# Single-row transfers by SyncE and ScalarE for one chunk in 18 batches of each layer of a graph network kernel

## The diff under test

In 18 batches of each layer (rounds 1 to 9, r = 3 and r = 1) GpSimd gathers 31 chunks. The rows of chunk 31 (`WIDE_C`) are fetched by 128 DMAs of one row each, into a new tile `wide` with two halves. For each such batch SyncE loads the list of the 128 source nodes into `regs_wide`, reads it in groups of up to 16 into registers, and issues for each register a DMA from that row of the table to one partition of `wide`. In the attention layers SyncE issues the rows of both kinds of batches, in four portions in each batch (`wide_part`): 55 rows in batches with r = 0 to 3 and 36 in r = 4, 256 in a round. In the last layer SyncE issues those for r = 3, four behind each step's loads in the batches r = 4, 0, 1, 2, and ScalarE those for r = 1, four behind each step's `rows` in r = 2, 3, 4, 0. Each row counts 16 on a semaphore of its own half and layer. In an attention batch VectorE waits for all 128 rows and copies them into `G[:, r, 31]` ahead of `logits`; in the last layer TensorE turns them straight from `wide`. SyncE also waits for the stores of the first table at the end of `first_loads`.

```diff
+WIDE_C = CB - 1
+WIDE_R = (3, 1)
+WIDE_N = 9
...
+        def wide_at(l, b, r, it):
+            return r in WIDE_R and (not isinstance(b, int) or 1 <= it <= WIDE_N)
...
+            def wide_load(l, b, r, it):
+                k = WIDE_R.index(r)
+                sp.dma_start(regs_wide[0:1, k, :], d_wide[bass.ds(b, 1), :]).then_inc(wide_idx, 16)
+
+            def wide_rows(l, r, it, lo, hi):
...
+                if lo == 0:
+                    sp.wait_ge(wide_idx, wide_listed(l, r, it))
...
+                        sp.wait_ge(*n_free(l, r, it))
...
+                for p in range(lo, hi, 16):
+                    n = min(16, hi - p)
+                    for j, at in enumerate(registers(regs_wide[0:1, k, p:p + n])):
+                        sp.dma_start(wide[p + j:p + j + 1, k, 0:width], to[bass.ds(at, 1), :]).then_inc(sem_in, 16)
...
+                if l == 2:
+                    steps = {4: ((a, soon, 0, 32),), 0: ((a, late, 32, 64),), 1: ((a, late, 64, 96),), 2: ((a, late, 96, P),), 3: ()}[r]
+                else:
+                    steps = {0: ((a, late, 0, 55),), 1: ((a, late, 55, 110),), 2: ((a, late, 110, P), (c, soon, 0, 37)),
+                             3: ((c, soon, 37, 92),), 4: ((c, soon, 92, P),)}[r]
...
                         drel_load(l, b + 4, 2)
+                    wide_part(l, b, r, it, 0, 4)
...
                     sel_load(l, b + 2, (r + 2) % RING, it + (r + 2) // RING)
+                    wide_part(l, b, r, it, 1, 4)
...
                         mask_load(l, b + 2, (r + 2) % RING, it + (r + 2) // RING)
+                    wide_part(l, b, r, it, 2, 4)
...
                         drel_load(l, b + RING, 0)
+                    wide_part(l, b, r, it, 3, 4)
...
                         step_load(b, st_)
+                        wide_part(l, b, r, it, st_, NS)
...
-                    for c in range(chunks_of(b)):
+                    for c in range(WIDE_C if wide_at(l, b, r, it) else chunks_of(b)):
...
+                        from_wide = s * SC + j == WIDE_C and wide_at(l, b, r, it)
+                        frm = wide[:, WIDE_R.index(r), 0:HID] if from_wide else G[:, r, s * SC + j, 0:HID]
...
+                    for j, node in enumerate(registers(regs_wide[0:1, 1, first:first + 4])):
+                        act.dma_start(wide[first + j:first + j + 1, 1, 0:HID], ztable[bass.ds(node, 1), :]).then_inc(sem_in, 16)
...
                             rows(b - 1, pr, NS - 1)
+                        wide_rows(r, it, s)
...
+                    if wide_at(l, b, r, it):
+                        dve.wait_ge(*wide_landed(l, r, it))
...
+                        vec.tensor_copy(G[:, r, WIDE_C, 0:TW], wide[:, WIDE_R.index(r), :]).then_inc(wide_used, 1)
```

More of the change, by code:

```diff
@@ L62 @@
 EPS = 1.0e-5
+assert all(0 < r < RING and RING * WIDE_N + r < LAST_B for r in WIDE_R)
 assert KB * P == NCH and KB <= KQ and HEADS * CB == P and NH * 2 == NT
@@ L112, in columns, with gnn_program @@
     return slice(at, at + widths[name])
-def gnn_program(nc, x, xt, dst_rows, dst_ends, dst_last, d_idx, d_ew, first, rest, out):
+def gnn_program(nc, x, xt, dst_rows, dst_ends, dst_last, d_idx, d_wide, d_ew, first, rest, out):
     with ExitStack() as ctx:
@@ new lines, in n_free, with wide_part @@
+            def n_free(l, r, it):
+                if l < 2:
+                    n = l * 2 * WIDE_N + 2 * (it - 1) + (1 if r == WIDE_R[1] else 2) - 2
+                    return (wide_used, x_groups(7) + n) if due(n) else None
+                if isinstance(it, int) and it == 1:
+                    return (wide_used, x_groups(7) + 4 * WIDE_N)
+                return (v_turned, NS * (RING * (it - 1) + r + 1))
+            def wide_part(l, b, r, it, j, parts):
+                a, c = WIDE_R
+                late, soon = it, it + 1
+                if l == 2:
[3 more added lines that the diff above has]
+                             3: ((c, soon, 37, 92),), 4: ((c, soon, 92, P),)}[r]
+                for w, at, lo, hi in steps:
+                    if isinstance(at, int) and not 1 <= at <= WIDE_N:
+                        continue
+                    first, last = lo + (hi - lo) * j // parts, lo + (hi - lo) * (j + 1) // parts
+                    if last > first:
+                        wide_rows(l, w, at, first, last)
+                if j == parts - 1 and r in (1, 4 if l < 2 else 3):
+                    w, at = (c, soon) if r == 1 else (a, soon)
+                    if not isinstance(at, int) or 1 <= at <= WIDE_N:
+                        wide_load(l, RING * at + w, w, at)
@@ L502, in first_loads @@
                     sel_load(0, u, u, 0)
+                for n in range(4):
+                    sp.wait_ge(stored[n], 16 * (NG // 4 + (1 if n == 0 else 0)))
             def gat_loads(l):
@@ L983, in turn_v @@
                     if s % 2 == 0:
[L984 to L985 removed]
+                        pe.wait_ge(pieces[r][s // 2], piece_landed(b, r, it, s // 2))
                         pe.nop(nofuse=True)
@@ L1277, in rows, with registers, wide_rows @@
                                    ACT.Copy).then_inc(r_made, 1)
+                def registers(v):
+                    _, values = nc.values_load_multi_w_load_instructions(
+                        v, engines=[ENG.Activation], min_val=0, max_val=N_NODES - 1, bass_reorder=False,
+                        skip_runtime_bounds_check_because="the source of an edge is a node")
+                    return values
+                def wide_rows(r, it, s):
+                    w = WIDE_R[1]
+                    at = it + 1 if r > w else it
+                    if r == w or (isinstance(at, int) and not 1 <= at <= WIDE_N):
+                        return
+                    sem_in, _ = wide_landed(l, w, at)
+                    first = 32 * (r - w - 1 if r > w else 3) + 4 * s
+                    if first == 0:
+                        act.wait_ge(wide_idx, wide_listed(l, w, at))
+                        act.nop(nofuse=True)
+                        if isinstance(at, int) and at == 1:
+                            act.wait_ge(wide_used, x_groups(7) + 4 * WIDE_N)
+                        else:
+                            act.wait_ge(v_turned, NS * (RING * (at - 1) + w + 1))
+                        act.nop(nofuse=True)
+                    for j, node in enumerate(registers(regs_wide[0:1, 1, first:first + 4])):
+                        act.dma_start(wide[first + j:first + j + 1, 1, 0:HID], ztable[bass.ds(node, 1), :]).then_inc(sem_in, 16)
                 def body(b, r, it):
```

49 lines of the change are left out of this document (45 added, 4 removed).

## What the kernel has to compute

```python
def gat_conv(x, edge_index, W, att_src, att_dst, bias):
    h = (x @ W).reshape(N, HEADS, HEAD_DIM)
    e = a_src[src] + a_dst[dst]; e = jnp.where(e > 0, e, NEG_SLOPE * e)
    ex = jnp.exp(e - segment_max(e, dst)[dst])
    alpha = ex / (segment_sum(ex, dst)[dst] + 1e-16)
    return segment_sum(h[src] * alpha[:, :, None], dst).reshape(N, HIDDEN) + bias
...
msgs = z[edge_dst] @ Wd + z[edge_src] @ Ws + edge_weight[:, None] * ww[None, :] + bm
agg = jax.ops.segment_max(msgs, edge_dst, num_segments=n)
```

## Baseline

| | us |
|---|---|
| median of 3 runs | 6815.23 (6813.4 to 6815.98) |
| the profiled execution | 6814.9 |
| its span, first to last instruction | 6812.9 |
| TensorE busy | 5081.2 (75%) |
| GpSimd busy | 4934.2 (72%) |
| ScalarE busy | 4639.4 (68%) |
| VectorE busy | 4110.6 (60%) |

### Its profile

How to read it: one execution, slowest core, us unless ns; L and a number is a source line. 1 busy time by engine, 2 the same in 40 slices (tenths; PEclk the granted TensorE clock), 3 DMA queues, 4 the chain that set the end, 5 groups by cost and what they waited for, 6 DMA issues and landing times.

```text
span 6812.9 us, 133017 instructions
## 1 busy us (share of the span) xinstructions
PE 5081.2 (75%) x24591; PEld 4770.6 (70%) x24591; DVE 4110.6 (60%) x11908; ACT 4639.4 (68%) x10625; POOL 4934.2 (72%) x5211
## 2 busy tenths in 40 slices
PE   7988888888887898888888888755555556555557
PEld 6988888888886788888887888744554545455455
DVE  4655555555556465555555555665666666666667
ACT  4877777777776687777777777674555555555558
POOL 6777777777775777777777777557777777777772
PEclk6555555555555655555555555567788888888889
DMA  7333333333332433333333333265556665665564
GB/s 208 94 87 87 91 89 86 90 90 88 86 91 53 129 91 89 90 88 87 91 90 87 87 92 89 63 187 160 170 163 166 180 169 163 171 178 167 162 184 137
DMA packets 719455, 812.61 MB, mean 119 GB/s; under 512 B 170824, under 2 KB 532626, under 8 KB 718466
## 3 DMA queue, kind: packets, MB, share of 16 engines
q1 hardware_dynamic: 558482, 468.06, 23.6%
q0 software_dynamic: 159968, 334.75, 21.3%
q10 hardware_dynamic: 144, 0.14, 0.0%
HBM read 753.61 MB, written 48.89 MB: 118 GB/s over the span
## 4 chain that ended last, share of the span: by engine, by line
PE 22%; POOL 14%; issue 10%; DVE 10%; DMA 6%; DVEq 2%; ACT 1%; SPq 1%; POOLq 0%; ACTq 0%
POOL G L737 14%; PE bA L848 8%; PE bS L883 7%; DVE acc L1503 4%; DMA st<-d_neg 3%; PE bE L883 2%; DVE bA L1738 2%; PE bM L883 2%; DMA G<-ztable,idx 2%; DMA G<-table,idx 2%; DVE ch L1744 1%; PE bA L758 1%; DVEq L1503 1%; DVE G L1570 1%; DVEq L1360 1%
## 5 line engine op out<-in xcount | busy, mean ns | idle before, releaser
L737 POOL DMA_INDIRECT G<-table,idx x3322 | 3139.0, 945 | 1031.3 <-issue 914.5
L883 PE MATMUL bS<-G,S 128*128 x8816 | 2031.9, 390 | 363.0 <-DVE acc L1503 222.2
L883 PEld LDWEIGHTS bS<-G,S 128*128 128x128 f32 x8816 | 1750.1, 280 | 481.3 <-issue 473.3
L737 POOL DMA_INDIRECT G<-ztable,idx x1661 | 1567.2, 944 | 522.2 <-issue 471.5
L1145 ACT ACTIVATE S<-iota_row,nd 128x128 f32<-128x128 f32 x5904 | 1864.3, 387 | 82.0 <-issue 33.8
L848 PEld LDWEIGHTS bA<-adst,st 128*128 128x128 f32 x7872 | 1796.5, 333 | 117.5 <-issue 113.9
L848 PE MATMUL bA<-adst,st 128*128 x7872 | 1696.3, 340 | 83.7 <-issue 73.4
L1503 DVE TENSOR_TENSOR acc<-acc,bS 128x136 f32 (+1 forms) x4408 | 1279.4, 290 | 569.8 <-DVE acc L1503 91.4
L1149 ACT ACTIVATE S<-S,one_col 128x512 f32<-128x512 f32 x1476 | 1065.3, 722 | 47.9
L1124 ACT ACTIVATE st<-xd,neg_p 128x512 f32<-128x512 bf16 x972 | 689.6, 709 | 526.0 <-PE bA L848 500.9
L758 PE MATMUL bA<-ident,G 128*128 128x128 f32 x1664 | 329.0, 339 | 686.2 <-DVE ch L1744 574.4
(11 more groups left out here) (220 smaller groups left out, 3648.6 us busy)
## 6 DMA issues: line engine op xcount, KB each, us to landing
xd<-d_drel SPq DMA_DIRECT2D x328, 384.0 KB, 4.5
xd<-in_ew SPq DMA_DIRECT2D x312, 256.0 KB
st<-d_neg SPq DMA_DIRECT2D x312, 256.0 KB
G<-table,idx POOLq DMA_INDIRECT x3322
isend<-in_ew SPq DMA_DIRECT2D x104, 256.0 KB
isend<-d_neg SPq DMA_DIRECT2D x104, 256.0 KB
G<-ztable,idx POOLq DMA_INDIRECT x1661
table<-G SPq DMA_DIRECT2D x48, 264.0 KB, 4.3
```

The source lines that it names most:

```text
L737: pool.indirect_dma_start(G[:, r, c, 0:width], None, from_table, bass.IndirectOffsetOnAxis(ap=idx[:, r, c:c + 1], axis=0)).then_inc(gather ...
L883: mm = pe.matmul(bank_of(l, u, r, k)[:, j * w:(j + 1) * w], S[:, onehots(r, i), s, :], Gf[:, bass.ds(chunk_at[0][s], w)], start=True, stop ...
```

## Timing with the edit

Change in run time: -0.96%.

The changed kernel takes 6750.48 us (median of 4 runs, 6749.61 to 6752.16); the kernel before took 6815.6 us beside it. The ratio is 0.9904, with a 95% interval of 0.9892 to 0.9916: 65 us less. The forecast was 6748 us. The profiled execution has a span of 6748.4 us (6812.9 before), and the TensorE clock granted over it is 0.624 (0.621 before), so the clock explains nothing of it.

What follows compares the result with a forecast made beforehand. GpSimd's gather issue was taken to bound all three edge stages. 6814.9 us less 54 x 1.248 = 67.4 gives 6747.5, plus 0.3 for the median: 6748 us, with the added work costed at nothing; range 6740 to 6840.

Steps and rivals of the forecast that it cites:

- The bound and the saving: All three edge stages: GpSimd's gather issue is the bound; removing 54 gathers of 1.248 us saves 67.4 us.
- SyncE's sum: SyncE, attention-layer round of five batches: 134 + 30 + 14 + 6 = 184 us (178 to 191) of 197.2.
- Both ends of the bound: SyncE's one-row issue: between 0.333 us (same-shape loads) and 0.575 us (reshaped list); 0.333 taken, 134 us a round.
- Register loads: SyncE, attention layers: 24 loads a round, 8 us if cost is per load, 21 if per register; 14 taken.
- the rest: SyncE, attention-layer round, besides rows and register loads: 30 us of present work and 6 us at the loop turn.
- The first rival: SyncE becomes the bound of the attention layers, slower: 6900 us or 7524 us, chances 0.13 and 0.05.
- The rule that was set aside: SyncE's register loads: about 200 ns per register, 51 us a round, SyncE 221 us, some 350 us slower; chance 1 in 100.
- The xd load: A batch's first xd load, attention layers: issued behind 8 us of new rows, yet in time for ScalarE by some 2 us.
- part of the gain goes back into waits: Loaded batches: late xd loads or rows, or gathers landing slower, cost half the gain, 6781 us; chance 0.10.
- ScalarE in the last layer: Its step with rows takes 4.3 to 4.9 us, round at most 196 of 197.2; rival as bound 6826 us, chance 0.09.
- SyncE's part there: Last layer: 2.1 us of rows and 0.4 us of register load between step loads, a step 3.7 us.
- The signs: Trace checks: SyncE is the bound if mask-load waits vanish and VectorE waits for new-tile rows, or rows stand 0.575 us apart.

Runs made afterwards that it cites:

- kernels with one part each: The change kept only in the attention layers, or only in the last layer, each against the kernel before: ratios 0.9934 and 0.9968.
- the moved loads: The change with attention-layer portions shifted so every SyncE register load starts at a multiple of four list entries, against the kernel before: ratio 0.9901.
- the same 64 transfers: Every fourth attention-layer row fetched twice, 64 more a turn: 7045.4 us on the change, 6747.9 us on the change with register loads at multiples of four.

## Review

### Why the prediction was right, and where its steps were not

**The bound and the saving** were right as argued. GpSimd's gathers stay 1.248 us apart, VectorE still waits for them in 92 batches (474.7 us in all, against 526.9 us), and 65 of the 67.4 us came. The kernels with one part each show that the gain is proportional to the gathers, 45 and 22 us.

**SyncE's sum** (184 us booked) was off by 13 us, with two larger errors against each other. Rows were over-sized: 134 us booked, with an issue of 0.333 us; measured is an issue of 0.228 us, and 14 rows in 6.08 us, (6.08 - 0.23) / 13 = 0.45 us apart; in 24 groups that is 232 x 0.45 + 24 x 0.23 = 110 us. Both ends of the bound (0.333 and 0.575) were too high, since no row of before is a transfer of one row. Register loads were under-sized: 14 us booked, 49.0 measured. The earlier trace rows show loads of four registers at one kind of place only, and on another queue; neither of the two ways in which I extended them (8 or 21 us) could see that the place in the list counts. In a turn of 197.3 us without a wait that leaves 38 us for the rest, where 36 were booked. Within the rest the loop turn was over-sized: 6 us booked, and 2.4 to 3.1 us lie in the change's attention layers between the branch that closes SyncE's loop and the next instruction, so SyncE's old loads take some 35 us and not 30. The room was 1 us at most, not 6 to 19. The first rival, SyncE as the bound at 0.18, deserved more: had the rows cost the 0.52 us that I booked, with these loads, the turn would have been 134 + 49 + 38 = 221 us and the kernel slower than before. The forecast held to 2.5 us because the cover held, and that the cover held is in part luck: two errors of 24 and 35 us that the prediction did not see cancelled for the most part, and what they left over, with 2 us more on the rest, used up the room almost to the last.

**The rule that was set aside.** The change's 24 loads of 256 registers took 49.0 us a turn, 0.19 us per register; at multiples of four it is 21.1 us, 0.08 per register. The Trainium skill, "Runtime: NRT & Kernel Launch", section "Instruction fetch mechanics", has about 200 ns per register; an estimate from that figure is 51 us for 256. By the mean of these loads that figure was right, and the prediction, which gave it 1 in 100 on the strength of the earlier trace rows, was wrong to; where the list begins at a multiple of four the measurement contradicts it. Its outcome (some 350 us slower) did not follow, because the rows were cheaper by 24 us a turn: SyncE came to 197 us and not to the 221 worked out for that case.

**The xd load** "in time by some 2 us" was not in time: ScalarE waits for it 53 times, 144.3 us in all, where it had waited twice. The portion ahead of it takes up to 3.1 us for its register load instead of the 0.5 booked. It cost nothing that can be seen: with the moved loads the waits are back at two and the time is the same. The case "part of the gain goes back into waits" had its mechanism, but not its price.

**ScalarE in the last layer**: 4.3 to 4.9 us a step booked, 3.93 measured (a load of 0.48, four rows in 1.76 us, issued while activations run). The issue beside an activation, one of the two ends, was the right one. SyncE's part there: four rows stand in 1.53 us, not 2.1, and it still waits 385.7 us for gathers between 4700 and 6400 us. VectorE's wait for the step loads stays what it was, 342.6 us in 70 waits (361.9 in 47 over the whole span before).

**The signs** listed at the end need one correction. "The waits at the mask load are gone" came true in nearly every turn with rows and still did not mean that SyncE was the bound. It only meant that there was next to no room. What decides is whether the engine behind the queue waits for it, here VectorE for the new tile.

### What to carry to other kernels

Work that is moved to a queue that only waits is free up to the length of that queue's turn, and then costs its full price in every turn: the same 64 transfers cost 0 or 295 us. So sum up the queue's whole turn, register loads included, and before trusting a cover add a known load to it and see from which point the time moves. A queue without a single wait may be just in time or far too late; read the waits of the engines that it feeds.

### What the runs showed of the hardware

- A register load is short where it begins at a multiple of four entries (of four bytes) of its list: 16 registers in some 1.2 us, as against 14 in 3.1 us elsewhere. In the kernel with the moved loads 4, 8, 12 and 16 registers took 0.50, 0.72, 0.94 and 1.17 us. In the change 13 and 14 registers from such a place took 1.17 and 1.38, so each register beyond a multiple of four added some 0.22 us, as much as each one of a load elsewhere (3.07 / 14). Why was not looked into.
- Four registers at such a place took 0.50 us on SyncE's queue, 0.48 on ScalarE's and 0.331 us on TensorE's; one register took 0.55 us where it was loaded alone.
- Issuing a transfer of one row took 0.228 us, against 0.333 for the loads of the earlier trace rows; on SyncE's queue it costs 0.45 us with its address steps, 0.33 us without them. On ScalarE's queue the first transfer behind a register load took 0.46 us; on SyncE's none took more than 0.304.
- Where SyncE's loop turns, 0.2 to 0.3 us lay between the closing branch and the next instruction in the attention layers before and 2.4 to 3.1 us after the change, with 256 rows in the loop. In the last layer it was 3.9 to 5.8 us before and 2.8 to 3.6 after. Why was not looked into.
- A transfer of one row is two packets: ScalarE's queue went from 144 packets to 2448 with its 1152 rows. The 6912 transfers did not lengthen the gathers: one took 0.944 us in the median before and after.
